# A state-space convolution, GLU and gated FFN on eight cores: the convolution output is stored by chunk, in other runs and another channel order

### Which function is being tuned?

```python
# L = 8192 tokens, D = 512 channels, N = 32 states, float32
x_in = layernorm(x) @ in_W.T + in_b
u = swapaxes(x_in, 1, 2)                                  # channels x tokens
k = 2.0 * einsum('hn,hnl->hl', Ceff, K).real
y = irfft(rfft(u, n=2 * L) * rfft(k, n=2 * L), n=2 * L)[..., :L]      # a causal convolution per channel
y = gelu(y + u * D_skip[:, None])
z = einsum('oh,bhl->bol', glu_W, y) + glu_b[None, :, None]            # contracts over the channels h
a, g = split(z, 2, axis=1)
out = swapaxes(a * sigmoid(g), 1, 2) @ out_W.T + out_b + x_normed
x = x + layernorm(out)
# then the FFN: a mean gate g over the tokens mixes 8 expert weight sets into W1 and W2,
# and x + layernorm(ffn(layernorm(x))) is returned
```

### What was edited?

The scratch tensor `y_d` becomes (chunk, channel x token) with 1152 elements of padding to a row. Each group of four rounds of output is stored in two transfers of 64 partitions, each partition as one run of 4 KB; before it was one transfer of 128 partitions with eight runs of 512 B each. The channels so lie in `y_d` in another order: inside 16 channels, first the 8 even ones and then the 8 odd ones. The rows of the GLU weights are copied into a scratch `glu_w_d` in the same order, by two DRAM-to-DRAM transfers of 1 MB at the start of the kernel, and the GLU stage waits for them before it loads the weights from there. The loads of `y_t` read four runs of 512 B a partition where they read one run of 2 KB.

```diff
@@ project_and_powers, SyncE, after the first loads of x
                 for c in range(XT):
                     load(sp, c)
+                for h in range(2):
+                    sp.dma_start(glu_w_d.rearrange("(n h r) c -> h n r c", h=2, r=8)[h],
+                                 glu_WT.rearrange("(n r h) c -> h n r c", h=2, r=8)[h]).then_inc(glu_laid, 16)
                 for b in range(ROUNDS):
                     save_round(b)
@@ convolve, ScalarE: keep_y
                     if k >= YS:
-                        act.wait_ge(y_saved[k % YS], 16 * (k // YS))
+                        act.wait_ge(y_saved[k % YS], 32 * (k // YS))
@@ convolve, ScalarE: save_y
                     act.wait_ge(y_kept, k + 1)
                     channels = 2 * PAIR * Q
-                    to = s.y[k * channels:(k + 1) * channels, :].rearrange("(k h) (c p) -> k (h c) p", h=2, p=P)
-                    act.dma_start(to.rearrange("k r p -> r k p"), y_s[:, k % YS].rearrange("r j i p -> r (j i) p")
-                                  ).then_inc(y_saved[k % YS], 16)
+                    to = s.y[:, k * channels * P:(k + 1) * channels * P].rearrange("c (h r) -> h c r", h=2)
+                    for h in range(2):
+                        act.dma_start(to[h], y_s[CH * h:CH * h + CH, k % YS].rearrange("r j i p -> r (j i p)")
+                                      ).then_inc(y_saved[k % YS], 16)
...
-                    act.wait_ge(y_saved[i], 16 * ((last - i) // YS + 1))
+                    act.wait_ge(y_saved[i], 32 * ((last - i) // YS + 1))
@@ glu_and_gate, SyncE
-                    sp.dma_start(y_t[:, n % YR], s.y[k * P:(k + 1) * P, b * BT:(b + 1) * BT]).then_inc(y_loaded[n % YR], 16)
+                    sp.dma_start(y_t[:, n % YR].rearrange("p (c t) -> p c t", c=TB),
+                                 s.y[b * TB:(b + 1) * TB, k * P * P:(k + 1) * P * P].rearrange("c (p t) -> p c t", t=P)
+                                 ).then_inc(y_loaded[n % YR], 16)
...
                 for n in range(KD):
                     load_y(n)
+                sp.wait_ge(s.glu_laid, 32)
                 for k in range(KD):
-                    sp.dma_start(glu_stage[:, k], glu_WT[k * P:(k + 1) * P, :]).then_inc(glu_w_loaded[k], 16)
+                    sp.dma_start(glu_stage[:, k], s.glu_w[k * P:(k + 1) * P, :]).then_inc(glu_w_loaded[k], 16)
@@ the scratch tensors
-    s.y = scratch("y_d", (D, L))
+    s.y = scratch("y_d", (CH, D * P + Y_PAD))        # Y_PAD = 1152
+    s.glu_w = scratch("glu_w_d", (D, 2 * D))
```

More of the change, by code:

```diff
@@ L36 @@
 NBLK = CH // TB
+Y_PAD = 1152
 POW = 8
@@ L78, in three_pass, with project_and_powers @@
     return done
-def project_and_powers(nc, s, x_rev, in_WT, in_b, log_dt, C_re, C_im, log_A_real, A_imag, D_skip, u,
+def project_and_powers(nc, s, x_rev, glu_WT, in_WT, in_b, log_dt, C_re, C_im, log_A_real, A_imag, D_skip, u,
                        scan_same, scan_cross, tap_weights, skip):
     ident, minus_half, powers_d = s.ident, s.minus_half, s.powers
+    glu_w_d, glu_laid = s.glu_w, s.glu_laid
     with ExitStack() as ctx:
@@ L1046, in _, with glu_and_gate @@
                                    ).then_inc(zeros_saved, 16)
-def glu_and_gate(nc, s, x, glu_WT, glu_b, out_WT, out_b, gate_w1T, gate_b1, TW1T, TW2T, own_mask, own_x1, gate_sum):
+def glu_and_gate(nc, s, x, glu_b, out_WT, out_b, gate_w1T, gate_b1, TW1T, TW2T, own_mask, own_x1, gate_sum):
     with ExitStack() as ctx:
@@ L1894, in s4d_glu_and_gated_ffn @@
         s.fin_saved = sem("fin_saved")
+        s.glu_laid = sem("glu_laid")
         s.relaid = sem("relaid")
@@ L1901, in s4d_glu_and_gated_ffn @@
             skip = sb("skip", [P, G // QUADS])
-            project_and_powers(nc, s, x_rev, in_WT, in_b, log_dt, C_re, C_im, log_A_real, A_imag, D_skip, u,
+            project_and_powers(nc, s, x_rev, glu_WT, in_WT, in_b, log_dt, C_re, C_im, log_A_real, A_imag, D_skip, u,
                                scan_same, scan_cross, tap_weights, skip)
@@ L1907, in s4d_glu_and_gated_ffn @@
         gate_sum = sb("gate_sum", [P, KD, NBLK])
-        glu_and_gate(nc, s, x, glu_WT, glu_b, out_WT, out_b, gate_w1T, gate_b1, TW1T, TW2T, own_mask, own_x1, gate_sum)
+        glu_and_gate(nc, s, x, glu_b, out_WT, out_b, gate_w1T, gate_b1, TW1T, TW2T, own_mask, own_x1, gate_sum)
         mixed_ffn(nc, s, gate_w2T, gate_b2, W1T, b1, W2T, b2, TW1T, Tb1T, TW2T, Tb2, own_x1, gate_sum, out)
```

### Where does the old version spend its time?

One profiled execution on the slowest core, in us unless ns is written; L12 is line 12 of the kernel. 1 busy time (PEld: TensorE's weight loads), 2 busy tenths in 40 slices (PEclk: granted clock), 3 DMA queues, 4 the chain that ended last, 5 costly groups with the idle time before them and its releaser, 6 DMA issues. The chain is left out here.

```text
span 1942.7 us, 29621 instructions; the slowest of 8 cores (1914.7 to 1942.7 us)
## 1 busy us (share of the span) xinstructions
PE 1566.8 (81%) x10181; PEld 1186.0 (61%) x10181; DVE 1265.6 (65%) x3265; ACT 851.3 (44%) x1860; POOL 537.8 (28%) x678
## 2 busy tenths in 40 slices
PE   3998666467777767478999999999999994388797
PEld 3776555354444433266777777777777773276675
DVE  4888999069253440147666776767776663989994
ACT  5997554245656656442333333333333221222222
POOL 1324555300000000004444344444444441122313
PEclk9999888697888777678999999999999997587888
DMA  3223454565878777687433433444443302799991
GB/s 88 76 72 97 121 135 109 144 161 142 212 202 219 209 209 229 200 189 202 130 131 130 130 130 130 136 135 136 140 137 126 123 7 82 252 297 310 306 310 52
DMA packets 209869, 308.31 MB, mean 159 GB/s; under 512 B 24048, under 2 KB 119024, under 8 KB 209720
## 3 DMA queue, kind: packets, MB, share of 16 engines
q1 hardware_dynamic: 155072, 266.65, 45.5%
q10 hardware_dynamic: 53240, 35.59, 6.7%
q0 software_dynamic: 1408, 4.18, 0.9%
HBM read 268.36 MB, written 106.94 MB: 193 GB/s over the span
## 5 line engine op out<-in xcount | busy, mean ns | idle before, releaser
L1450 POOL TENSOR_TENSOR rstdc<-varc,minus_half 128x1 f32<-128x1 f32 x192 | 153.2, 798 | 869.1 <-DVE varc L1314 869.1
L76 PE MATMUL zp<-g_hi,gw_hi 128*128 128x512 f32 x512 | 209.1, 408 | 29.2 <-DVE gw_lo L1413 25.2
L76 PE MATMUL zp<-g_lo,gw_hi 128*128 128x512 f32 x512 | 205.0, 400 | 0.0
L76 PE MATMUL zp<-g_hi,gw_lo 128*128 128x512 f32 x512 | 204.9, 400 | 0.0
L852 PE MATMUL yp<-taps,u 128*64 128x128 f32 x1024 | 147.1, 420 | 35.4 <-DMA taps<-kernel_d 34.1
L1794 DVE SCALAR_TENSOR_TENSOR mixed<-expert,gate,mixed 128x1024 f32<-128x1024 f32 x112 | 164.2, 1466 | 8.0 <-DMA expert<-tw_d 1.1
L953 ACT ACTIVATE carry<-states 32x126 f32<-32x126 f32 x512 | 158.2, 309 | 25.3 <-PE yp L861 13.6
L1017 DVE TENSOR_TENSOR scan_a<-scan_same,states 128x64 f32<-128x64 f32 x248 | 55.8, 225 | 171.8 <-ACT states L907 163.4
L1259 ACT ACTIVATE hp<-hp,gate_bias 128x512 f32<-128x512 f32 x64 | 42.4, 662 | 254.8 <-PE hp L76 254.8
L1235 ACT ACTIVATE work<-zp,half_bias 128x512 f32<-128x512 f32 x64 | 44.0, 688 | 198.0 <-PE zp L76 198.0
L76 PEld LDWEIGHTS zp<-g_hi,gw_hi 128*128 128x128 f32 x512 | 98.4, 192 | 51.1 <-DVE gw_lo L1413 25.4
(11 more groups left out here) (267 smaller groups left out, 4019.6 us busy)
## 6 DMA issues: line engine op xcount, KB each, us to landing
expert<-tw_d SPq DMA_DIRECT2D x128, 512.0 KB, 5.5
taps<-kernel_d SPq DMA_DIRECT2D x64, 512.0 KB
tw_d<-in_TW1T SPq DMA_DIRECT2D x64, 512.0 KB, 5.4
tw_d<-in_TW2T SPq DMA_DIRECT2D x64, 512.0 KB, 6.6
pg_in<-powers_d SPq DMA_DIRECT2D x64, 256.0 KB, 6.2
pg_out<-powers_d SPq DMA_DIRECT2D x128, 128.0 KB, 9.3
y_d<-y_s ACTq DMA_DIRECT2D x32, 512.0 KB, 14.7
y_t<-y_d SPq DMA_DIRECT2D x64, 256.0 KB, 6.5
```

Source lines behind the costliest of these rows:

```text
L76: done = nc.tensor.matmul(out_, a, b, start=(first and k == 0 and m == 0), stop=(last and k == pairs - 1 and m == 2))
L1450: nc.gpsimd.tensor_tensor(rstdc[:, which, i], varc[:, which, i], s.minus_half[:, :], ALU.pow).then_inc(root[which], 1)
```

### What were the times without the change?

| | us |
|---|---|
| median of 3 runs (lowest to highest) | 1945.66 (1945.56 to 1984.79) |
| the profiled execution: its time | 1944.52 |
| its span, slowest core (fastest core) | 1942.7 (1914.7) |
| busy in the span: TensorE, VectorE, ScalarE, GpSimd | 1566.8, 1265.6, 851.3, 537.8 |
| first and last store of `y_s` to `y_d` issued at | 461.8, 809.2 |
| first load of `y_t` from `y_d` issued at | 812.9 |

### What did the forecast say?

Between 460 and 809 us neither TensorE nor transfers were taken as saturated; TensorE lost time to late loads. Gains of 10 us (store wait) and 6 us (load waits), less 5 us of costs, made 11 us faster: 1935 us, 1905 to 1954.

### Faster or slower?

The edit hardly moved the run time (+0.47%).

The change makes the kernel slightly slower: 1958.10 us (median of 16 runs, 1947.55 to 2041.25) against 1947.76 us (median of 16, 1944.60 to 2028.73). The ratio of the undisturbed runs is 1.0047, 95% interval 1.0029 to 1.0065, which is about 9 us. The forecast was 1935 us. (Three runs of each kernel took 1984 us and more; they are left out of the ratio.)

A forecast was written before the change was run, and what follows sets the result against it.

The forecast's parts named there:

- The copy of 2 MB at the start: Start of the kernel: the added copy of the GLU rows was counted as a loss of 1 us.
- A second issue per store: Convolution's output, ScalarE: 32 more issues of 0.37 us, 12 us mostly in idle time, counted as a 2 us loss.
- with an eighth of the packets it should land in perhaps half of that: Convolution's output: a y store, landing in 14.9 us before, should land in perhaps half with fewer packets.
- The wait of 19.9 us mostly goes: Convolution's output: ScalarE's 19.9 us wait for a y store to free its buffer mostly goes; half, 10 us, counted gained.
- A tenth of the load waits, 6 us: Convolution's output: of TensorE's 66.6 us waiting for taps and input powers, a tenth, 6 us, was counted as gained.
- The strongest counter-case: Convolution's output: larger store packets take bandwidth from taps and powers, load waits grow by 22 us; time 1957 us.
- The cost per byte, 17.4 bytes per ns: Transfers in the convolution: both queues move 17.4 bytes per ns, so 4 KB runs save only 10 to 20% of 942 us.
- The hand-over to the GLU stage: Between convolution and GLU: the 3.7 us hand-over stays; y loads in four times the packets cost 1 to 2 us.

### Why was the prediction wrong?

The forecast was 1935 us, 11 us faster, from 16 us gained and 5 us lost. The kernel became about 9 us slower. The main cause is the splitting of the y store in two issues on ScalarE: with that alone changed, the convolution's output takes 354.4 us, not 343.0. The larger runs give back 5.7 us of it. The start copy of the GLU rows comes on top, and in the kernel's time it costs as much as the whole new store: each of the two by itself has a ratio of 1.0031, some 6 us.

- "The copy of 2 MB at the start I count as 1 us": this term missed. With the copy alone added to the old kernel the ratio is 1.0031 (1.0012 to 1.0050), 6 us. The step took the copy as bytes on engines that had room, and did not ask who waits beside it. VectorE's first setup operation waits for small loads, which ended at 14.1 us and now end at 22.5 us, and what follows makes up little of it. Issued at 207 us instead, the copy held up one save of GpSimd's powers by 9.4 us, the projection grew by 7 us, and the total was no better (1.0068).
- "A second issue per store, 0.37 us x 32 = 12 us on ScalarE, mostly in its idle time, counted 2 us": this missed by 9 us of the convolution. With the old store split in two and nothing else changed, the convolution's output takes 354.4 us, not 343.0; with the second half issued by GpSimd it takes 344.4. ScalarE is busy only some 217 of the 343 us there, but the issues stand in its instruction order, between the carried states and the next `v`, and TensorE waits for both: with the split ScalarE stood idle at an issue for 12.4 us (0.0 before), and TensorE's matmuls waited 23.5 us for ScalarE (16.7 before). An issue also cost more than the row that it was priced by: that one was of the undivided transfer (0.37 us), the half transfer takes 0.58 us alone and 0.64 us in pairs (medians), and at most 4.8 us. The idle share of an engine does not say what an extra instruction costs at its place.
- A store took 14.9 us to land, and "with an eighth of the packets it should land in perhaps half of that": the number came, 7.1 us, but mostly for another reason. With the store split and its runs left at 512 B a transfer already landed in 7.9 us: it has half the bytes. The larger runs took off only the rest. "The wait of 19.9 us mostly goes": right, it went altogether, and that is the larger runs' doing, for with the store split in runs of 512 B ScalarE still waited 11.7 us (old layout) and 14.7 us (new), and 12.8 us before (means of the cores). But it was worth less than the 10 us counted: from runs of 512 B to 4 KB, with this wait gone, the convolution fell from 355.3 to 349.6 us, 5.7 us.
- "A tenth of the load waits, 6 us" gained: wrong in sign. TensorE's waits for loads in the convolution, mean of the cores, rose from 71.9 to 83.6 us. With the store split but in 512 B runs they were 74.0 (old layout) and 75.3 us (new), and with 4 KB 82.9: it is the larger runs that come with longer load waits. So the gain that was counted as 16 us was 5.7 us, and this term missed by as much as the second issue. The strongest counter-case, larger store packets that take bandwidth from the loads in bursts, came within 1 us of the measured time, and that is in part luck: it named a thing that happens, at half the size (11.7 us for 22), and left out the two issues and the copy. Against the longer load waits stands less waiting of TensorE's matmuls for ScalarE (11.3 us after, 16.7 before, 23.5 with the split alone), though its weight loads waited longer for it (16.1 us, 9.1 before).
- The cost per byte, 17.4 bytes per ns in either queue, foretold that long runs would save little engine time, 10 to 20%, and they did: 19.7 bytes per ns, 12% less time per byte.
- The hand-over to the GLU stage was counted as 1 to 2 us longer; it is 0.7 us longer.

The Trainium skill's page "DMA: Bandwidth & Descriptors", section "Issuing engines are not separate DMA queues", says that issuing from several engines at once saves only the time that a sequencer takes to start a transfer, "which is usually small relative to the DMA itself". Here that time was 0.6 us against 7 to 9 us to land, small indeed, and giving half of the issues to another engine still took 10 us out of the convolution's 354.4.

What stays open: why an issue takes longer when a second one follows at once, and why a half-height transfer of 512 B runs takes 0.58 us to issue where the full-height one takes 0.37. GpSimd's half also goes through another queue and leaves earlier than it would in ScalarE's order, and with it ScalarE's wait for a free buffer fell from 11.7 to 0.0 us; no run holds this apart from the issue that ScalarE no longer makes. Nor was a store in 4 KB runs timed without the second issue on ScalarE in a way that tells anything (the one run of that kind, one transfer with 2 as the outermost dimension of its target, took 2161 us). In the kernel as changed TensorE's longer waits are for loads, and ScalarE stood idle at an issue for 4.9 us, not 12.4; so what the second issue costs beside the larger runs is not shown. The stretches come from one profiled execution of each kernel. The one transfer of 128 runs aside, the three kernels with one issue of ScalarE lie at 342.6, 343.0 and 344.4 us, the five with two at 349.1 to 355.3; by the kernels' times the split alone has a ratio of 1.0023 (1.0001 to 1.0045), and with GpSimd's half 1.0012 (0.9991 to 1.0033).

### What carries over to other kernels?

Price an added DMA issue by its place in the issuing engine's order and by who waits for the instruction behind it, not by that engine's idle share; two smaller transfers in place of one are a cost that must be earned, and one to try on an idle engine's queue. A copy "at the start, where nothing happens" meets the small setup loads on which all depends: look for the first wait on a DMA, and put the copy where no transfer with a waiter is under way (no run here found such a place). Longer runs, and a smaller transfer more so, make stores land sooner, but what that is worth is the wait for them that is on the path, less what they take from loads beside them.

### What did the runs show of the hardware?

- Issuing a y store took ScalarE 0.37 us for 128 partitions with eight 512 B runs each, 0.58 us for 64 partitions with the same runs, 0.57 us for 64 partitions with one run of 4 KB each (medians; the last in pairs, 0.45 us at least). The longest issue of an undivided store took 1.6 to 3.0 us on each core; in pairs of 512 B runs the longest took 4.8 us, and the half that stood alone at most 0.68 us.
- Packets of 512 B and the mixed, larger packets of the loads cost the same per byte in the convolution (17.4 bytes per ns), and the stores in 4 KB runs only a little less: 15.72 MB in 15.6% of 16 x 320 us, 19.7 bytes per ns (with the small transfers of the same queue).
- A store of 512 KB in 512 B runs landed in 13.9 to 15.2 us, half of it in 7.2 to 8.8 us, and half of it in 4 KB runs in 5.8 to 7.1 us (medians of the eight cores, 480 to 800 us).
- Beside a copy of 2 MB from DRAM to DRAM on SyncE's queue, a load of 256 KB on ScalarE's queue landed in 14.5 to 19.1 us over the eight cores, where it took 6.7 to 9.0 us without.
- A store of 128 rows of 4 KB whose target had 2 as its outermost dimension took the kernel from 1953 us (two transfers of 64 rows) to 2161 us, with the transfer engines together busy less than half of the time.
